# Counts from the choice matrix, tables of tiles a step sooner, the last groups routed in iteration 0, row numbers in four buffers

### Which function is being tuned?

```
x = x + retention(layernorm(x), ctx, ctx)         # q, k rotated and decayed, causal
h = layernorm(x).reshape(4096, 128)
scores = h @ router_w.T + router_bias             # 16 experts
topv, topi = top_k(scores, 2);  w = softmax(topv)
# for each chosen expert e of a token:
hidden = tanh(h @ mag[e]) * cos(softplus(h @ freq[e]) + 0.1 + phase[e])   # 256 wide
y = sum over the two of w * (hidden @ down[e])
x = x + y * rsqrt(mean(y * y) + 1e-6) * norm_w
```

### What does the change do?

It does four things.

- Both counts of the chosen experts are made in the step of the positions, from the running sum and the choice matrix of that group, instead of by a matmul on the sum a step later. They lie in one PSUM area, taken when the positions are done.
- The first table of tiles is made in steps 0 and 1 of the last group of attention instead of 0 to 2; the second in iteration 1 instead of 2, and the iteration that turned tile 3 behind the table has lost its exception.
- The positions, weights and slots of group 6 come earlier within iteration 0, and group 7 is normalised, scored, chosen and placed within iteration 0 instead of 0 and 1.
- Row numbers of the tiles lie in four buffers instead of two, and the copy of them that the output scatters used is gone.

The diff:

```diff
--- before.py
+++ after.py
@@ -190,8 +190,7 @@
         te_i, tb_i = sb("te_i", NT, I32), sb("tb_i", NT, I32)
 
         xt = [sb(f"xt{i}", TG * ROW) for i in range(2)]
-        xid = [sb(f"xid{i}", TG, I32) for i in range(2)]
-        oid = [sb(f"oid{i}", TG, I32) for i in range(2)]
+        xid = [sb(f"xid{i}", TG, I32) for i in range(4)]
         xtT = [sb(f"xtT{i}", QUAD * P) for i in range(2)]
         th = [t[:, 0:PAIRS * 4 * H].rearrange("p (m k c) -> p m k c", m=PAIRS, k=2) for t in (turned, masked)]
         rr = [ca[:, i * TG * H:(i + 1) * TG * H] for i in range(2)]
@@ -212,7 +211,7 @@
 
 
         P_XT, P_DOWN = ps[:, 4, :], [ps[:, i, :] for i in (5, 6)]
-        P_CNT = [ps[:, 2, P:P + E], ps[:, 7, 2 * P:2 * P + E]]
+        P_CNT = ps[:, 7, 2 * P:2 * P + E]
         P_PHASE = [ps[:, 5, 0:2 * NT1], ps[:, 7, 3 * P:3 * P + 2 * NT2]]
 
         identity = cst[:, C_IDENT:C_IDENT + P]
@@ -226,9 +225,9 @@
             xln_done xln_turned xln_copied logits_done
             lg_done max_done maxi_done oh_done sel_done pos_done posb_done prod_done slot_done
             row_copied row_id msum_done macc_copied v12_done
-            cnt_done cnt_taken tab tab_ready scores_apart ratio_done eps_done pads_done pad_ready
+            cnt_taken tab tab_ready scores_apart ratio_done eps_done pads_done pad_ready
             phase_ready chosen_done phase_turned phT_ready
-            idx_copied ids_ready xt_turned xt_copied mf_done abs_done relu_done tanh_done ln_done sin_done
+            idx_copied xt_turned xt_copied mf_done abs_done relu_done tanh_done ln_done sin_done
             theta_sum turns_done theta_done hid_done down_done o_copied
             y_done sq_done rms_var rms_log rms_done yn_done out_ready out_done""".split()
         s = {n: sem(n) for n in names}
@@ -440,21 +439,12 @@
                 pe.wait_ge(c_in[i], 16 * g + 16)
                 wait(pe, s["k_copied"], m)
                 wait(pe, s["state_done"], m)
-                if m == GRP * (R_EARLY + 3) + 2:
-                    pe.wait_ge(s["cnt_taken"], 1)
                 pe.transpose(PK, k, identity).then_inc(s["k_turned"], 1)
-                if m == GRP * (R_EARLY + 3) + 1:
-                    count_chosen(0, R_EARLY)
                 for c in range(1, CHUNKS):
                     for g in range(4):
                         mm = pe.matmul(ps[32 * g:32 * g + 32, 2, (c - 1) * 32:c * 32], k[0:c * CHUNK, 32 * g:32 * g + 32],
                                        cs[i][0:c * CHUNK, 32 * g:32 * g + 32], start=True, stop=True)
                 mm.then_inc(s["state_sum"], 1)
-
-            def count_chosen(phase_of, R):
-
-                pe.wait_ge(s["macc_copied"], R + 2)
-                pe.matmul(P_CNT[phase_of], ones_b[:, :], macc[:, :], start=True, stop=True).then_inc(s["cnt_done"], 1)
 
             def turn_phase(phase_of, lo, n):
 
@@ -502,6 +492,8 @@
             def logits(R):
                 pe.wait_ge(s["xln_copied"], R + 1)
                 wait(pe, s["posb_done"], R)
+                if R == R_EARLY + 1:
+                    pe.wait_ge(s["cnt_taken"], 1)
                 for b in range(GRP):
                     mm = pe.matmul(P_LG[:, b * E:(b + 1) * E], xlnT[:, b * P:(b + 1) * P], rwT[:, :], start=True, stop=True)
                 mm.then_inc(s["logits_done"], 1)
@@ -511,6 +503,10 @@
 
                 pe.wait_ge(s["sel_done"], R + 1)
                 pe.wait_ge(s["macc_copied"], R + 1)
+                if R in (R_EARLY, NG - 1):
+                    pe.matmul(P_CNT, ones_b[:, :], macc[:, :], start=True, stop=False)
+                    for b in range(GRP):
+                        pe.matmul(P_CNT, ones_b[:, :], msel[:, b * E:(b + 1) * E], start=False, stop=(b == GRP - 1))
                 pe.matmul(P_POS, before_b[:, :], msel[:, :], start=True, stop=False)
                 for b in range(GRP - 1):
                     pe.matmul(P_POS[:, (b + 1) * E:].rearrange("p (b e) -> p b e", e=E), ones_b[:, :],
@@ -586,32 +582,28 @@
                 first, last = t_in(T, 0, NTG), t_in(T, 1, NTG + 1)
                 if first:
                     mag_freq(T, 0)
+                    if T == 0:
+                        positions(NG - 2)
                     turn_x(T, par, 1)
-                    if isinstance(T, int) and T == 0:
+                    if T == 0:
+                        turn_xln(NG - 1)
                         pe.wait_ge(s["x2_done"], B)
                     mag_freq(T, 1)
-                    if isinstance(T, int) and T < 2:
-                        positions(NG - 2 + T)
                     mag_freq(T, 2)
+                    if T == 0:
+                        logits(NG - 1)
+                    if T == T_EARLY - 1:
+                        turn_phase(1, NT1, NT2)
+                        pe.wait_ge(s["tab_ready"], 2)
                     mag_freq(T, 3)
-                if isinstance(T, int) and T == 0:
-                    turn_xln(NG - 1)
-                    turn_x(1, 1, 0)
-                    logits(NG - 1)
-                elif isinstance(T, int) and T == 1:
-                    pe.wait_ge(s["posb_done"], NG)
-                    count_chosen(1, NG - 1)
-                    turn_x(2, 0, 0)
-                elif t_in(T, 0, NTG - 1) and not (isinstance(T, int) and T == T_EARLY - 1):
+                if t_in(T, 0, NTG - 1):
                     turn_x(T + 1, 1 - par, 0)
+                if T == 0:
+                    positions(NG - 1)
                 if last:
                     old = table(pe, te_i, T - 1, E - 1)
                     down(T - 1, 0, old)
                     down(T - 1, 1, old)
-                if isinstance(T, int) and T == T_EARLY - 1:
-                    turn_phase(1, NT1, NT2)
-                    pe.wait_ge(s["tab_ready"], 2)
-                    turn_x(T + 1, 1 - par, 0)
             tiles_loop(pe, tiles)
 
 
@@ -692,7 +684,7 @@
                         copy_rows(G - 2)
                     if i == 2 and is_in(G, 1, NG):
                         normalise(G - 1)
-                    if i == 3 and is_in(G, 2, NG):
+                    if i == (0 if G == NG - 1 else 3) and is_in(G, 2, NG):
                         scale_weights(G - 1)
                     if i == 3 and G == 1:
                         act.wait_ge(s["phase_in"], 16)
@@ -701,7 +693,6 @@
             groups_loop(act, body)
             take_xln(NG - 2)
             copy_rows(NG - 2)
-            normalise(NG - 1)
 
             def tanh(T, par, p):
 
@@ -740,9 +731,13 @@
                 first, last = t_in(T, 0, NTG), t_in(T, 1, NTG + 1)
                 if first or last:
                     act.preload_act_table_set("silu_and_others")
+                if T == 0:
+                    normalise(NG - 1)
                 if first:
                     take_x(T, 1)
                     tanh(T, par, 0)
+                if T == 0:
+                    take_xln(NG - 1)
                 if last:
                     sine(T - 1, 1 - par, 0)
                 if first:
@@ -752,22 +747,18 @@
                     sine(T - 1, 1 - par, 1)
                 if first:
                     tanh(T, par, 3)
-                if isinstance(T, int) and T == 0:
-                    take_xln(NG - 1)
-                if t_in(T, 0, NTG - 1) and not (isinstance(T, int) and T == T_EARLY - 1):
+                if t_in(T, 0, NTG - 1):
                     take_x(T + 1, 0)
                 if first:
 
                     act.preload_act_table_set("natural_log")
-                    for h in range(2):
-                        logarithm(T, par, h)
-                if isinstance(T, int) and T == 0:
-                    copy_rows(NG - 1)
+                    logarithm(T, par, 0)
+                    if T == 0:
+                        copy_rows(NG - 1)
+                    logarithm(T, par, 1)
                 if last:
                     take_outputs(T - 1, 1 - par, 0)
                     take_outputs(T - 1, 1 - par, 1)
-                if isinstance(T, int) and T == T_EARLY - 1:
-                    take_x(T + 1, 0)
             take_x(0, 0)
             tiles_loop(act, tiles)
 
@@ -959,8 +950,8 @@
 
             def take_counts(k):
 
-                dve.wait_ge(s["cnt_done"], k + 1)
-                dve.tensor_copy(cnt[:, :], P_CNT[k]).then_inc(s["cnt_taken"], 1)
+                dve.wait_ge(s["pos_done"], (R_EARLY, NG - 1)[k] + 1)
+                dve.tensor_copy(cnt[:, :], P_CNT).then_inc(s["cnt_taken"], 1)
 
             def whole_tiles():
 
@@ -1049,16 +1040,17 @@
                         if not (isinstance(G, int) and n + 1 >= B):
                             take_k(n + 1, (i + 1) % 4)
                             take_state(n + 1, (i + 1) % 4)
-                    if G == NG - 1 and i == 0:
-                        take_counts(0)
                     if i == 1 and is_in(G, 2, NG):
                         take_logits(G - 2)
                     if i == 3 and is_in(G, 2, NG):
                         take_positions(G - 2)
+                        if G == R_EARLY + 2:
```

(71 more changed lines are left out.)

### What did one profiled run look like?

One profiled execution on the slowest core, in us unless ns is written; L12 is line 12 of the kernel. 1 busy time (PEld: TensorE's weight loads), 2 busy tenths in 40 slices (PEclk: granted clock), 3 DMA queues, 4 the chain that ended last, 5 costly groups with the idle time before them and its releaser, 6 DMA issues.

```text
span 385.9 us, 11978 instructions
## 1 busy us (share of the span) xinstructions
PE 251.1 (65%) x4163; PEld 230.7 (60%) x4163; DVE 281.7 (73%) x744; ACT 226.7 (59%) x454; POOL 239.1 (62%) x244
## 2 busy tenths in 40 slices
PE   0178879887868898488785299989988984100000
PEld 0157768776757786488785199979977974000000
DVE  5279878897977678517999469998989696005990
ACT  1134647564855446348795369999988893204540
POOL 0355624688787877545887763867877877760451
PEclk9999998989998889569899689999999896755555
DMA  8715665768765531387821577866876511107832
GB/s 260 179 37 161 187 191 157 202 217 230 194 193 173 178 95 45 101 268 263 255 98 41 184 232 265 282 202 184 285 237 209 193 37 38 38 7 244 261 88 59
DMA packets 63351, 65.31 MB, mean 169 GB/s; under 512 B 7455, under 2 KB 44609, under 8 KB 63296
## 3 DMA queue, kind: packets, MB, share of 16 engines
q1 hardware_dynamic: 58688, 55.54, 47.1%
q0 software_dynamic: 4608, 9.04, 7.2%
HBM read 31.30 MB, written 12.81 MB: 114 GB/s over the span
## 4 chain that ended last, share of the span: by engine, by line
PE 27%; issue 24%; POOL 16%; DVE 14%; DMA 6%; ACT 5%; SPq 4%; DVEq 1%; POOLq 1%; ACTq 0%
POOL expert_outputs L1293 12%; PE ps L475 8%; PE ps L570 5%; PE ps L450 3%; PE ps L493 2%; DVE masked L1224 2%; PE ps L438 2%; DMA expert_outputs<-ob,oid 2%; PE ps L437 2%; DVE ca L1105 1%; POOL routed_rows L1262 1%; PE ps L506 1%; DVE hb L1142 1%; DVE ca L1125 1%; PE ps L489 1%
## 5 line engine op out<-in xcount | busy, mean ns | idle before, releaser
L1262 POOL DMA_INDIRECT routed_rows<-rowb,slots x64 | 69.0, 1078 | 39.2 <-issue 36.0
L570 PE MATMUL ps<-xtT,wst 128*128 128x128 f32 x640 | 83.0, 289 | 7.5 <-ACT masked L713 3.8
L570 PEld LDWEIGHTS ps<-xtT,wst 128*128 128x128 f32 x640 | 79.2, 202 | 9.8 <-ACT masked L713 4.6
L1293 POOL DMA_INDIRECT expert_outputs<-ob,oid x40 | 48.3, 1208 | 22.1 <-issue 10.5
L628 ACT COPY turned<-ps 32x128 f32<-32x128 f32 x128 | 32.9, 257 | 48.5 <-PE ps L438 47.2
L1293 POOL DMA_INDIRECT expert_outputs<-rowb,oid x40 | 47.8, 1194 | 16.4 <-issue 12.5
L579 PE MATMUL ps<-wdn,hb 128*128 x320 | 42.1, 293 | 12.1 <-DVE hb L1142 9.9
L579 PEld LDWEIGHTS ps<-wdn,hb 128*128 128x128 f32 x320 | 39.9, 205 | 14.4 <-issue 14.2
L475 PE MATMUL ps<-turned 128*128 128x128 f32 x256 | 39.3, 301 | 6.3 <-issue 5.9
L1105 DVE SCALAR_TENSOR_TENSOR ca<-ps,phT 128x512 f32<-128x512 f32 x40 | 27.4, 684 | 21.6 <-PE ps L570 19.3
L1239 POOL TENSOR_TENSOR rstd<-ve,halfneg 128x8 f32<-128x8 f32 x11 | 18.5, 1678 | 35.2 <-DVE ve L833 20.7
(11 more groups left out here) (137 smaller groups left out, 618.4 us busy)
## 6 DMA issues: line engine op xcount, KB each, us to landing
wst<-wmf SPq DMA_DIRECT2D x80, 256.0 KB, 3.6
turned<-in_v_blocks SPq DMA_DIRECT2D x32, 256.0 KB, 3.1
xt<-routed_rows SPq DMA_DIRECT2D x80, 66.0 KB
xa<-in_x SPq DMA_DIRECT2D x8, 256.0 KB, 3.1
masked<-in_ctx SPq DMA_DIRECT2D x16, 128.0 KB, 3.6
cs<-in_ctx SPq DMA_DIRECT2D x32, 64.0 KB, 3.2
masked<-expert_outputs SPq DMA_DIRECT2D x8, 256.0 KB, 3.0
ca<-expert_outputs SPq DMA_DIRECT2D x8, 256.0 KB, 3.4
```

The costliest lines, as they stand in the source:

```text
L570: mm = pe.matmul(ps[:, 2 * q + k, (2 * i + c) * P:(2 * i + c + 1) * P], wst[p][:, w:w + P], xtT[h][:, (2 * q + i) * P:(2 * q + i + 1) * P] ...
L1262: pool.indirect_dma_start(xg, bass.IndirectOffsetOnAxis(ap=slots[R % 2][:, c:c + 1], axis=0), rowbs[R % 2][:, c * ROW:(c + 1) * ROW], None ...
L1293: pool.indirect_dma_start(yg, bass.IndirectOffsetOnAxis(ap=oid[par][:, t:t + 1], axis=0), ob[par][:, t * P:(t + 1) * P], None, bounds_chec ...
```

### What were the times without the change?

| | |
|---|---|
| time, median of 3 runs | 387.71 us (387.59 to 390.31) |
| profiled execution: time, span | 387.68 us, 385.9 us |
| busy PE / DVE / ACT / POOL | 251.1 / 281.7 / 226.7 / 239.1 us |
| output scatters (L1293) | 40 x 1208 ns and 40 x 1194 ns |
| row scatters (L1262) | 64 x 1078 ns |
| chain that ended last, by engine | PE 27%, issue 24%, POOL 16%, DVE 14%, DMA 6% |

### Faster or slower?

Run time went down by 3.8%.

The kernel after takes 375.09 us in the median of 10 runs, the kernel before 389.24 us beside it: a ratio of 0.962 (95% interval 0.958 to 0.966), some 14.8 us less. The two profiled executions have spans of 385.9 and 374.4 us, 11.5 us apart; the rest is that the profiled run of before took less than the median of its kernel (387.68 us) and that of after more (376.19 us).

The account below looks back on a forecast made before the run. The prediction took GpSimd's scatters to set the end from tile 3 on, with a hole before it. From 387.7 us it took 10 and 5 us, 372.7 us, and predicted 373.0 us, range 367.0 to 380.0 us.

Parts of the forecast that it names:

- The hole before tile 3: Late second table leaves TensorE idle 6.40 us, VectorE 8.45 us before tile 3; made in iteration 1, it closes the hole.
- The second copy of the row numbers: Copy in GpSimd's scatter chain, which sets the end from tile 3 on; dropping it was to save 5 us.
- 10 us for the earlier outputs of tile 2: First term: with the hole before tile 3 closed, tile 2's outputs are copied about 10 us sooner.
- GpSimd ready 5 us ahead of tile 2's outputs: GpSimd ready 7 us sooner, at about 222 us, ahead of tile 2's outputs at about 227 us.
- earlier slots: Group 6's slots some 5 us sooner, its positions being placed ahead of the second turn of tile 0.
- The copy at 0.7 us each for seven tiles: Second term: dropping the row-number copy saves about 0.7 us for each of seven tiles left on GpSimd, 5 us.
- 1.5 us of routing work: Some 1.5 us of routing work was to fall into idle time of iteration 0.
- The other side: Routing packed into iterations 0 and 1 makes engines wait for each other; the hole only moves, giving 389 us.

### Why was the prediction right?

The prediction was 373.0 us from 387.7, a gain of 14.7 us; measured were 375.09 us beside 389.24 us for the kernel before, a gain of 14.2 us by the medians and 14.8 by the ratio. The total and both causes were right. One step in between was wrong, how early GpSimd would be ready for tile 2, and the size of each copy was too small; that the sum came so close is in part luck.

The main cause has two parts, and runs with one of them taken away separate them.

- **The hole before tile 3.** The prediction said that the second table of tiles, written late in iteration 2, held up tile 3, and that a table made in iteration 1 would close the hole. Shown: idle time before TensorE's turn of tile 3 fell from 6.40 us to none, and GpSimd's wait for tile 2's outputs from 7.47 to 0.31 us. With only the second table put back into iteration 2, and tile 3 turned behind it, the hole returned (6.31 us) and the kernel took 385.86 us, 8.5 us more by the ratios. With the whole change but the dropped copies the kernel took 384.65 us beside 390.72 us of before, 6.1 us less by the medians and 8.3 us by the ratio (0.979).
- **The second copy of the row numbers.** The prediction said that GpSimd sets the end from tile 3 on and that the copy is in its chain. Shown: with the copies dropped alone from the kernel before it took 385.52 us beside 390.72 us, 5.2 us less by the medians and 6.6 us by the ratio (0.983), with the hole as large as ever; with them put back into the kernel after, it was 6.6 us slower by the ratios.

By the ratios 8.3 and 6.6 us make 14.9, the whole of the gain; by the medians 6.1 and 5.2 make 11.3 of 14.2. The prediction added them because they act on different stretches: the first moves the start of tile 3, the second shortens the way from there to the end. That the two add up is borne out only roughly: the intervals of the ratios (5 to 11 and 4 to 9 us) leave room for a few us that only both parts together give. They do meet at one place, told below: two of the copies stand ahead of tile 2's outputs. Against the forecast of 10 and 5 us the first part measured less by itself and the second somewhat more; the errors offset each other in the sum.

**10 us for the earlier outputs of tile 2.** The prediction had tile 2's outputs 10 us sooner. Its first output scatter came 74.0 us after the turn of tile 0 before (237.16 - 163.12) and 64.3 us after it now (231.63 - 167.30), 9.7 us sooner. On the clock of the two profiles it is only 5.5 us, because tile 0 was turned at 163.1 us in the profile before and at 167.3 us in that after. This happens without the change too: the kernel before with only the copies dropped, whose attention is untouched, turned tile 0 at 167.50 us in its profile. The three variants of the kernel after turned it at 166.9 to 167.6 us. There is one profile of each, and what made the one of before earlier was not traced.

**GpSimd ready 5 us ahead of tile 2's outputs: the step that failed.** The prediction had GpSimd ready at about 222 us and the outputs at about 227, that is 59 and 64 us after the turn of tile 0. The outputs came as foreseen: ScalarE began to copy them at 230.07 us, 62.8 us after that turn. GpSimd didn't come as early: it ended tile 1's outputs at 231.33 us, 64.0 us after the turn, where before it was ready 66.6 us after it (229.69 us, the copy included). That is 2.6 us sooner and not 7. Its first scatter of group 6 did come 5.9 us sooner, counted from the turn of tile 0, but GpSimd then had to wait for outputs of the engines that compute: 4.60 us for tile 0's and 1.31 us for tile 1's. Timelines of ScalarE, the first copies of the outputs of tiles 0 and 1 in the kernel before, and of tiles 0, 1 and 2 in the kernel after:

```profile
196.17 1.06 ACT L737 COPY ob<-ps 128x512 f32<-128x512 f32 x2
...
213.98 1.06 ACT L737 COPY rowb<-ps 128x512 f32<-128x512 f32 x2
```

```profile
203.99 1.05 ACT L728 COPY ob<-ps 128x512 f32<-128x512 f32 x2
...
217.29 1.06 ACT L728 COPY rowb<-ps 128x512 f32<-128x512 f32 x2
...
230.07 1.05 ACT L728 COPY ob<-ps 128x512 f32<-128x512 f32 x2
```

And in the kernel after with only the second table put back, ScalarE's copies for tiles 0 and 1 and GpSimd's first scatter of tile 1:

```profile
200.35 1.06 ACT L729 COPY ob<-ps 128x512 f32<-128x512 f32 x2
...
217.69 1.06 ACT L729 COPY rowb<-ps 128x512 f32<-128x512 f32 x2
219.13 1.84 POOL L1289 DMA_INDIRECT expert_outputs<-rowb,xid  x1 [4.61 <-ACT rowb L729]
```

The wait for tile 1's outputs is the one that held. Counted from the turn of tile 0 (163.12, 167.30 and 167.49 us) they were copied at 50.9, 50.0 and 50.2 us: hardly sooner in any kernel, so earlier slots could not help GpSimd past them. Its scatters of tile 1 then took 12.6 us, where before they took 10.8. The longer wait, for tile 0's outputs, has another cause: they were copied at 33.1, 36.7 and 32.9 us. So it is the second table, whose operations on VectorE now lie in iteration 1, that pushed them back by 3.6 us, and not the routing packed into iteration 0, which the last of the three kernels has too. But without that delay GpSimd only waited longer for tile 1's outputs, 4.61 us.

In the kernel after GpSimd came last at tile 2 by under a us, so the sum hardly felt the step that failed. With the second copy put back into the kernel after it showed: tile 2's first scatter stood behind that copy and started at 236.42 us, 69.6 us after the turn of tile 0, where the kernel after has 64.3. About 2 us of the difference are the copy and the wait for it; the rest is that ScalarE copied tile 1's outputs 3.4 us later there, and why was not traced.

**The copy at 0.7 us each for seven tiles: too small, and one too many.** The copy and the wait for it took 1.44 us between two scatters against the 0.30 us of other gaps, and 1.18 us at the shortest, so about 1 us each. GpSimd's stretch from the first output of tile 3 to the end of the scatters fell by 5.7 us (92.05 to 86.37), and it holds six copies, those of tiles 4 to 9. The seventh, of tile 3, gave nothing: before, it lay inside the wait for landed outputs, and from the scatter ahead of tile 3's to tile 3's first it was 3.57 us with the copy and 3.65 us without. Seven times 0.7 and six times almost 1 us come close to each other: the 5 us of this term were near for a reason that the prediction did not have.

**What the earlier routing and the first table were worth.** The prediction counted the earlier slots as room for GpSimd and 1.5 us of routing work as time saved. With the second table put back and all of these kept, the kernel was as fast as with the dropped copies alone (ratios 0.984 and 0.983): no gain of their own can be seen, to within 3 or 4 us. They make the earlier second table possible. The first table over three steps instead of two gave 375.42 us, the same within the interval. Its table came 7 us later (157.85 against 150.90 us) and tile 0 was turned at 167.59 us, as in the kernel after (167.30): tile 0 does not wait for the table. It fits the scatters of group 4, which end some ten us before the turn of tile 0 in the profiles before and after (153.2 and 157.4 us), though no run moved them alone.

**The other side.** The way to lose named in the prediction was that the routing of the last two groups, packed into iterations 0 and 1, only moves the hole. It did not happen: tile 3 was turned without a wait. What moved was a smaller thing: the second table's operations delayed tile 0's outputs by 3.6 us, and that was taken in, as GpSimd had to wait for tile 1's outputs behind them in any case.

### What carries over to other kernels?

A late table or flag shows up as one wait on one engine, but its price is the delay that reaches the engine which sets the end; so one should follow the hole to that engine and subtract the slack that it had there. Before one adds two gains, one should ask whether one lies ahead of a wait that swallows it: the copies that stood ahead of the hole gave nothing while the hole was open, as GpSimd's wait in it grew from 7.47 to 10.76 us without them. On an engine that never rests between its instructions even a copy of eight numbers a row was worth a us, and with four buffers in turn it was not needed.

### What did the runs show of the hardware?

An indirect scatter of 128 rows took longer while the experts were being computed. While these iterations ran, the 40 output scatters of tiles 3 to 7 took 1.30 us in the mean in the kernel after (52 us in all); the last 16, most of them with VectorE done with its big operations at 315.2 us, took 0.97 us each (15.5 us). Timeline of GpSimd in the kernel after, in steady state and at the end:

```profile
268.72 0.97 POOL L1286 DMA_INDIRECT expert_outputs<-ob,xid  x1 [0.30 <-issue]
269.99 1.65 POOL L1286 DMA_INDIRECT expert_outputs<-ob,xid  x1 [0.30 <-issue]
271.95 1.42 POOL L1286 DMA_INDIRECT expert_outputs<-ob,xid  x1 [0.31 <-issue]
...
319.09 0.97 POOL L1286 DMA_INDIRECT expert_outputs<-ob,xid  x1 [0.30 <-issue]
320.37 0.97 POOL L1286 DMA_INDIRECT expert_outputs<-ob,xid  x1 [0.30 <-issue]
```

The Trainium skill, page "DMA: Bandwidth & Descriptors", section "SWDGE vs HWDGE vs iDMA", says that GpSimd writes the descriptors of its DMAs into rings in SBUF, and that VectorE shuts it out of that memory in its 2-port mode; the 1.30 against 0.97 us agree with such a contention, though no run here took VectorE's work away to show the cause. Nor was VectorE the only engine to stop: TensorE ended at 320.3 us and ScalarE's copies at 320.9 us, when five of the 16 scatters had already run at 0.97 or 0.98 us.

With the copies gone GpSimd and the engines that compute run at the same pace in the middle of the tiles: VectorE starts an iteration 12.78 us after the one before (254.81, 267.59), and GpSimd's first scatters of tiles 5 and 6 are 12.77 us apart (273.68, 286.45), with no gap over 0.31 us between its instructions. From tile 4 to tile 8 it was 13.3 us a tile on average in the kernel after, 13.8 us with the copies put back into it, and 14.1 us in the kernel before.

GpSimd runs behind the others all the same. Timeline of the kernel after, ScalarE's first copy of tile 5's outputs, its last copy of tile 9's, and GpSimd's first scatter of tile 9:

```profile
268.41 1.05 ACT L728 COPY rowb<-ps 128x512 f32<-128x512 f32 x2
...
320.34 0.59 ACT L728 COPY rowb<-ps 128x512 f32<-128x512 f32 x1 [1.84 <-PE ps L575]
...
324.21 0.97 POOL L1286 DMA_INDIRECT expert_outputs<-rowb,xid  x1 [0.30 <-issue]
```

Tile 5's outputs are there from 269 us and their first scatter starts at 273.68 us. Tile 9's first half was copied by 318.5 us; eight scatters of 0.97 us with 0.30 us between them from there would end at about 328 us, where the last one now ends at 334.1. So less work on GpSimd could still bring the end up to some 5 us nearer. This is an estimate, and no run tried it.
